# All weight loads of a fused attention, linear and FFN kernel ahead of its loop, between the first mask transfers

**Trace summary.** How to read it: one execution, slowest core, us unless ns; L and a number is a source line. 1 busy time by engine, 2 the same in 40 slices (tenths; PEclk the granted TensorE clock), 3 DMA queues, 4 the chain that set the end, 5 groups by cost and what they waited for, 6 DMA issues and landing times.

```text
span 460.5 us, 5914 instructions
## 1 busy us (share of the span) xinstructions
PE 445.1 (97%) x2073; PEld 316.6 (69%) x2080; DVE 314.0 (68%) x474; ACT 312.5 (68%) x387; POOL 4.1 (1%) x13
## 2 busy tenths in 40 slices
PE   8978899999999999999999999999999999999996
PEld 2545677777777777777777777877777887644443
DVE  1755875757575757575767676767666585788886
ACT  2778758576767686767676767777676667566652
POOL 0100000000000000000000000000000000000000
PEclk9999999999999999999999999999999999999999
DMA  7999999999999999999999999999999996943434
GB/s 274 419 414 419 412 419 376 421 364 421 415 421 406 419 349 423 408 419 389 419 403 418 366 419 411 418 392 416 416 413 344 338 393 260 372 169 143 177 137 184
DMA packets 30541, 168.11 MB, mean 365 GB/s; under 512 B 5667, under 2 KB 6051, under 8 KB 14116
## 3 DMA queue, kind: packets, MB, share of 16 engines
q1 hardware_dynamic: 26386, 153.61, 83.2%
q10 hardware_dynamic: 4114, 14.02, 7.9%
HBM read 153.99 MB, written 13.63 MB: 364 GB/s over the span
## 4 chain that ended last, share of the span: by engine, by line
PE 77%; DMA 16%; DVE 2%; SPq 1%; issue 1%; ACT 1%
PE dif L446 22%; DMA ring_i<-in_mask 16%; PE lin L471 10%; PE lin L470 10%; PE lin L472 10%; PE dif L598 5%; PE ab L381 5%; PE lin L598 3%; PE ab L426 2%; PE ab L419 2%; PE ab L598 2%; PE dif L372 1%; DVE ring L936 1%; PE dif L582 1%; PE ab L395 1%
## 5 line engine op out<-in xcount | busy, mean ns | idle before, releaser
L645 ACT ACTIVATE ring<-ring_i 128x1024 fp32r<-128x1024 int32 x161 | 164.4, 1052 | 64.7 <-DMA ring_i<-in_mask 64.1
L446 PE MATMUL dif<-ring,xs 128*128 128x512 f32 x504 | 171.6, 422 | 8.2 <-ACT ring L645 4.6
L446 PEld LDWEIGHTS dif<-ring,xs 128*128 128x128 f32 x504 | 87.1, 189 | 36.9 <-ACT ring L645 9.7
L471 PE MATMUL lin<-w_lo,xw 128*128 128x512 f32 x240 | 94.2, 393 | 0.0
L470 PE MATMUL lin<-w_hi,xw 128*128 128x512 f32 x240 | 94.0, 392 | 0.0
L472 PE MATMUL lin<-w_hi,xs 128*128 128x512 f32 x240 | 93.8, 391 | 0.0
L936 DVE TENSOR_SCALAR ring<-ring_i 128x1024 fp32r<-128x1024 int32 x95 | 64.9, 688 | 17.3 <-DMA ring_i<-in_mask 16.6
L471 PEld LDWEIGHTS lin<-w_lo,xw 128*128 128x128 f32 x240 | 45.0, 188 | 10.3
L472 PEld LDWEIGHTS lin<-w_hi,xs 128*128 128x128 f32 x240 | 45.1, 188 | 10.1
L470 PEld LDWEIGHTS lin<-w_hi,xw 128*128 128x128 f32 x240 | 45.0, 188 | 10.0
L943 DVE SCALAR_TENSOR_TENSOR h2t<-dif,const,h2t 64x1024 f32<-64x1024 f32 x31 | 39.7, 1280 | 4.2 <-ACT h2t L657 3.7
(11 more groups left out here) (149 smaller groups left out, 472.4 us busy)
## 6 DMA issues: line engine op xcount, KB each, us to landing
ring_i<-in_mask SPq DMA_DIRECT2D x128, 1024.0 KB, 10.1
back<-x_scratch SPq DMA_DIRECT2D x10, 512.0 KB, 8.1
out<-back SPq DMA_DIRECT2D x10, 512.0 KB, 2.6
w_raw<-in_w2t SPq DMA_DIRECT2D x8, 512.0 KB, 12.5
x_odd<-in_x ACTq DMA_DIRECT2D x7, 512.0 KB, 7.6
x_keep<-in_x ACTq DMA_DIRECT2D x6, 512.0 KB, 8.0
x_scratch<-x_odd ACTq DMA_DIRECT2D x6, 512.0 KB, 7.4
out<-x_keep SPq DMA_DIRECT2D x5, 512.0 KB, 2.6
```

The source lines that it names most:

```text
L446: mm = pe.matmul(dif[par][:, i, :], lhs, ring[:, t % R, i * HALF:(i + 1) * HALF], start=(c == 0), stop=(c == KC - 1))
L471: pe.matmul(lin[:, i, :], xw[:, k, :], w_lo[:, k, cols], start=False, stop=False)
L645: nc.scalar.activation(ring[:, t % R, :], ring_i[:, t % R, :], ACT.Copy, scale=2.0, bias=-1.0)\
```

**Starting point.**

| what | before |
|---|---|
| median of 3 runs | 461.32 us (460.97 to 462.04) |
| the profiled execution | 462.32 us, span 460.5 us |
| TensorE matmul busy | 445.1 us (97%) |
| VectorE, ScalarE busy | 314.0 us, 312.5 us (68% each) |
| DMA | 168.11 MB, mean 365 GB/s |
| mask transfers | 128 of 1024 KB, median 10.1 us from issue to landing |
| weight blocks into w_raw | 8 of 512 KB, median 12.5 us from issue to landing |

**Task.**

```python
x = x + attn(einsum('bct,bcd->bdt', x, cond_w[itok]))      # circular autocorrelation, top-k, softmax
sign = 2 * mask - 1
h = einsum('bsi,oi->bso', x, W) + b + coeff * einsum('bsi,bio->bso', x, sign)
amax = abs(h).max()                                        # over everything: the FFN starts after it
q = clip(round(h / (amax / 127)), -127, 127)
x = x + einsum('bsk,nk->bsn', q, w_int) * scale + bias
```

**Modification.** The loads of weight blocks 4 to 7 leave steps 1, 3, 5 and 7 of the first pair, and all blocks from 2 on stand ahead of the loop. Masks 2, 3 and 4 now stand behind three, five and six weight blocks (two, three and four before). Masks 5, 6, 7 and 8, issued in the loop, stand behind all eight (four, five, six and seven before).

```diff
             load_w(0)
             load_w(1)
             load_mask(1)
+            load_w(2)
             load_mask(2)
-            load_w(2)
+            load_w(3)
+            load_w(4)
             load_mask(3)
-            load_w(3)
+            load_w(5)
             load_mask(4)
+            load_w(6)
+            load_w(7)
 
             for p in range(PAIRS):
                 n, m = p + 1, p + 2
@@
                     if t < CHUNKS and s % 2 == 1:
                         load_mask(t // 2)
-                    if p == 0 and s in (1, 3, 5, 7):
-                        load_w(4 + s // 2)
```

**Forecast.** Transfers were taken to set the pace in the first pair, TensorE from the second at 23.02 us a pair. 461.3 + 5 - 2 = 464.3, taken as 464.2 us, 8 times in 10 between 461.5 and 466.3 us.

**After the run.** The kernel now needs 0.67% more time.

| what | after |
|---|---|
| median of 5 runs | 464.54 us (463.91 to 465.19); before beside it 461.34 us |
| ratio to before | 1.0067, 95% interval 1.0055 to 1.0078: slower |
| the profiled execution | 464.38 us, span 462.6 us |
| TensorE, VectorE, ScalarE busy | 447.2, 313.4, 310.9 us |
| DMA | 168.11 MB, mean 363 GB/s |

The account below looks back on a forecast made before the run.

Parts of the forecast that it names:

- Reordering a full queue moves no byte, it moves waits: First pair, DMA queue full at 410 to 416 GB/s: each 512 KB weight block put ahead delays a mask 1.28 us.
- Mask 5 counts and masks 2 to 4 don't: First pair: mask 5, behind eight blocks instead of four, lands 5.1 us later, and ScalarE already waited 0.49 us for it.
- ScalarE can't catch up, since its work of splitting the weights keeps its places: First pair after mask 5: ScalarE has 9.38 us of work in 10, in fixed order, weight splits among sign conversions.
- Nearly the whole 5 us should reach the end of the pair: End of the first pair: nearly all 5 us of mask 5's delay arrives where TensorE already waits 1.95 us for signs.
- 1.5 to 2 us back: Later pairs, from 215 us: undelayed DMA is some 5 us further ahead, so three pairs lose mask waits, regaining 1.5 to 2 us.
- The other side, absorption of the whole delay by transfers that are the true limit: Whole loop: DMA, not TensorE, is the limit, so time stays at 461.3 us; chance 0.15 for within 0.2%.

**Why the prediction was right, and where its terms were off.**

**The main cause, shown.** The changed kernel is slower by 0.67% (464.54 against 461.34 us) because mask 5, the first mask that is loaded inside the loop, stands behind all eight weight blocks on the one full queue, not behind four. Its conversion to signs starts at 35.14 us in place of 30.23, and the second pair begins 4.16 us late. As long as only loads are moved, the loss follows that one moment:

| weight loads | mask 5 converted, by profile | time against before |
|---|---|---|
| as before | 30.23 us | |
| blocks 6 and 7 in the loop again | 32.56 us | +0.22% |
| as changed, profiled and timed twice | 35.14 and 35.15 us | +0.67% and +0.58% |
| only blocks 4 to 7 moved, profiled and timed twice | 35.76 and 36.06 us | +0.95% and +0.79% |

**Reordering a full queue moves no byte, it moves waits: right.** It was forecast from 410 to 416 GB/s that each 512 KB block ahead of a mask costs it 1.28 us, so 2.6 us for masks 3 and 4 (two blocks more) and 5.1 us for mask 5 (four more). They came 2.6, 2.3 and 4.9 us late. The Trainium skill, "DMA: Bandwidth & Descriptors", section "Queues, rings and completion order", says that on each DMA engine the descriptors of one ring are consumed in ring order; the trace agrees, by these 4.9 us for 2.1 MB more ahead.

**Mask 5 counts and masks 2 to 4 don't: right.** With masks 2 to 4 put back in their old places and only blocks 4 to 7 moved, nothing was won: 466.22 us beside 461.73. Masks 6, 7 and 8 are later too, but behind mask 5 neither ScalarE nor VectorE waits for a mask in the rest of the first pair.

**ScalarE can't catch up, since its work of splitting the weights keeps its places: right as far as it sets the pace.** After mask 5 it worked from 35.14 to 44.6 us without a wait. With two of the splits taken out of that list, into the 3.13 us it had sat idle ahead of the mask, the second pair began 2.36 us late in place of 4.16, and the loss fell from 0.67% to 0.35%. ScalarE did win time later, 2.70 us late at 45.39, but by then it waited for TensorE, which was still 4.5 us late and carried the delay on.

**"Nearly the whole 5 us should reach the end of the pair": the mechanism held, the term was too large.** Of 4.91 us at mask 5, 4.16 us reached the second pair in one comparison of profiles; in another, 4.52 of 5.28 us. The forecast overlooked two waits of the kernel before that the change makes vanish. ScalarE sat idle 0.32 us for weight block 4 at 31.61 us; with the blocks early the lateness falls there from 4.91 to 4.49 us. And it sat idle 1.45 us for mask 8 at 42.69 us, with the next work on TensorE's results queued behind; there it falls to 4.13 us. The forecast took the 9.38 us of ScalarE's work between 30 and 40 us for a list without gaps up to the end of the pair.

**"1.5 to 2 us back": something came back, by 1.3 to 1.8 us in two comparisons, but from a smaller lead than was forecast.** From the second pair on both kernels go at 23.0 to 23.1 us a pair. Between 216 and 288 us the kernel before waits for late masks, 1.4 to 1.6 us over three pairs, and the changed kernel less. One pair of profiles shows the lateness fall from 4.16 to 2.37 us, 1.8 us back; another from 4.52 to 3.21, 1.3 us back. The forecast had DMA run on undelayed and get 5 us further ahead of TensorE. That step failed: DMA moved 384 GB/s from 20 to 60 us against 415 before, since the ring's slots came free late. A mask is issued when its slots come free, and in the median it landed 8.7 us later, against 10.1 before; by this row the transfers got some 1.4 us further ahead, an estimate. A kernel with the loads as before and TensorE alone held up about 4 us kept nearly all of it in its median (465.76 against 461.73 us), although its profiled, shortest execution gave 2.1 us back (3.68 us late, then 1.59). What decides how much comes back in an execution stays open.

**The other side, absorption of the whole delay by transfers that are the true limit: it didn't come.** DMA had a share of 0.99 to 1.03 in the kernel before from 10 to 340 us, and yet with TensorE alone held up by five extra matmuls (4.3 us) the median moved by 4.0 us, and each of the five executions by 1.9 to 4.2 us.

The two terms that were off, 5 for 4.2 to 4.5 and 2 for 1.3 to 1.8, erred in opposite ways on the sum, so that the forecast of +3 us came so close to the measured +3.2 and +2.5 us is in part luck.

**What to carry to other kernels.**

What is put ahead in a full DMA queue delays what stands behind it, here by 4.9 us for four blocks: before loads are moved up, ask which transfer now stands behind them, when its data is first used, and whether the engine that uses it has any idle time left to catch up. Interleaving a big, late-needed load with the stream in small pieces, as the kernel before does, kept the wait for mask 5 at 0.49 us here, where the change made it 3.13. A DMA share near 1 doesn't prove that the end is set by DMA; hold up the other engine by a known time and see whether the end moves.

**What was not expected.**

**TensorE's clock fell behind some of the waits.** In the changed kernel TensorE sat idle 3.19 us until 27.33 us and then ran at a granted clock of 0.52 from 28 to 30 us, near the 1.2 GHz level; busy time of those 2 us (columns as in the table by stretch) and then the timeline:

```profile
28.00:30.00 2.00, 2.00 (x8) 1.22 (x7) 1.47 (x2) 0.50 (x2) 0.00 (x0) 0.52 1.00 406
```

```profile
27.33 0.74 PE L448 MATMUL dif<-ring,xs 128*128 128x512 f32 x2 [3.19 <-ACT ring L647]
28.20 0.63 PE L473 MATMUL lin<-w_lo,xw 128*128 128x512 f32 x1
33.72 0.39 PE L473 MATMUL lin<-w_lo,xw 128*128 128x512 f32 x1
```

A matmul of the same line and shape took 0.63 us there and 0.39 us at 33.72 us. In the kernel before the clock stayed at 1.00 through these stretches. The Trainium skill, "TensorE: Matmul & The Clock Gate", Part 1, describes these two levels, the lower one after idling; the trace agrees, by 0.52 after 3.19 us. The length of one wait alone doesn't decide it: the clock fell again at 38 us, behind waits of only 1.90 and 0.47 us, and stayed at 1.00 in the kernel before behind the 1.95 us ahead of 47.53. By the chain it cost little here, since that runs through ScalarE from 35.14 to 44.6 us, and TensorE waited for ScalarE again at 44.61. The 0.83 between 10 and 20 us in the profile of the changed kernel need not come from the change, since the kernel with all loads as before and TensorE held up later, at 41 us, shows 0.83 there as well.

**The early lead of the transfers doesn't last.** DMA moved 320 GB/s from 50 to 60 us in the changed kernel and 414 in the kernel before: masks wait for ring slots that the late TensorE freed late. With the loads as before and TensorE alone held up it was 326 GB/s, so the early weights aren't needed for this.
